# Second attention of a two-layer perceiver: an earlier place for some queries and weight splits, score waits by half, and another order of its last steps

### What does this kernel compute?

```python
q_hk = (hidden_q @ Wq.T).reshape(b, s, H, K)
q_big = einsum('bshk,hkq->bshq', q_hk, w_kc_q)
kv_rope = kv_c * cos + rotate_half(kv_c) * sin
q_r = einsum('bshq,hqr->bhsr', q_big, W_qr)
k_r = einsum('bld,hdr->bhlr', kv_rope, W_kr)
attn = softmax(einsum('bhsr,bhlr->bhsl', q_r, k_r))
ctx_c = einsum('bhsl,bld->bhsd', attn, kv_rope)
ctx_lat = einsum('bhsd,hkd->bshk', ctx_c, w_kc_kv)
out = ctx_lat.reshape(b, s, H * K) @ Wo.T
x = x + out          # then: x + L1_attn(layernorm(x)), x + L1_ffn(layernorm(x))
```

### What was edited?

In each of the first three groups' step 6 (the last step that makes queries of the next group), ScalarE casts the queries before the other work of the step, and VectorE makes their low parts directly after that step's row maximum; in groups 1 and 2 it moves the context's low part to after the next step's maximum, and the low part of the fourth output weight `wo2` to its own step. In step 3 VectorE makes the low part of the first folded weight `w3` before the row maximum instead of after it. The scores of a group's first sequence wait for the queries of two heads before each half of the product, instead of for all four before the first. The last three steps are reordered: the transposes `ptr` come earlier, `y3` of tile 1 between two of them, and the contexts `cc` 3 before `y3` of tile 2; VectorE's additions of tiles 0 and 1 move with them. The arithmetic is the same.

```diff
 psum_plan:
-    order += [("y3", G1 - 1, 2), ("cc", G1 - 1, 3), ("T4", 0), ("T4", 1), ("y3", G1 - 1, 3)]
+    order += [("cc", G1 - 1, 3), ("y3", G1 - 1, 2), ("T4", 0), ("T4", 1), ("y3", G1 - 1, 3)]
 attention_step(n):
     g, s = n // NB, n % NB
+    last = G1 - 1
+    if n >= NB * G1 - 1:
+        return {NB * G1 - 1: [("sc", last, NB - 1), ("ptr", last, NB - 3)],
+                NB * G1: [("ptr", last, NB - 2), ("y3", last, 1), ("ptr", last, NB - 1), ("cc", last, 2)]}.get(n, [])
 TensorE:
             def scores(g, b):
-                if b == 0:
-                    for h in range(HG):
-                        pe.wait_ge(*emptied(("qp", g, h)))
                 o = begin(("sc", g, b))
                 for i in (0, 1):
+                    if b == 0:
+                        for h in (2 * i, 2 * i + 1):
+                            pe.wait_ge(*emptied(("qp", g, h)))
                     last = three(...)
...
+            contexts(G1 - 1, 3)
             output(G1 - 1, 2)
-            contexts(G1 - 1, 3)
 ScalarE, rounding_order(n):
-                return order
+                return sorted(order, key=lambda x: x[0] != "qp") if n % NB == 6 else order
 VectorE:
-            own = [(G1 - 1, 2), (G1 - 1, 3)]
+            own = [(G1 - 1, 2), (G1 - 1, 3)] + [(g, 3) for g in range(1, G1 - 1)]
...
                     if x[0] == "sc":
+                        if n == 3:
+                            fold_low1(("w3", 1, 0))
                         dve.wait_ge(*full(x))
                         dve.tensor_reduce(... ALU.max, negate=True).then_inc(max_made, 1)
...
                         if n == 3:
-                            for y in attention_step(1)[1:]:
-                                fold_low1(y)
+                            fold_low1(("w3", 1, 1))
+                        if n % NB == 7 and 0 < n // NB < G1 - 1:
+                            output_low(attention_step(n - 1)[-1])
+                        into = [y for y in attention_step(n) if y[0] == "qp"] if n % NB == 6 else []
+                        for y in into:
+                            fold_low1(y)
...
+                        if n == NB * G1 - 1:
+                            add_to_x(("y3", G1 - 1, 0), 0)
+                            x_stats(0)
...
                     elif x[0] == "cc":
-                        output_low(x)
+                        if n % NB != 6 or not 0 < n // NB < G1 - 1:
+                            output_low(x)
                     elif x[0] == "y3":
-                        if x[1:] != (G1 - 1, 1):
+                        if x[1:] != (G1 - 1, 0):
                             add_to_x(x, x[2])
-                        if x[1:] == (G1 - 1, 0):
-                            x_stats(0)
-                    elif n > 1 and (x[0] != "wo2" or x[1:] in own):
+                        if x[1:] == (G1 - 1, 1):
+                            x_stats(1)
+                    elif n > 1 and x not in into and (x[0] != "wo2" or x[1:] in own):
                         fold_low1(x)
-                if n == NB * G1:
-                    add_to_x(("y3", G1 - 1, 1), 1)
-                    x_stats(1)
```

More of the change, by code:

```diff
@@ L1923, in _ @@
                             dve.reciprocal(mxs[:, u + 4:u + 6], mxs[:, u + 2:u + 4]).then_inc(recip_made, 1)
-                        low(ptw[b % 4][:, 1, :, :].rearrange("p k n -> p (k n)"), x, ptw_high, n - 1,
+                        low(ptw[b % 4][:, 1, :, :].rearrange("p k n -> p (k n)"), x, ptw_high, NB * x[1] + b + 1,
                             ptw[b % 4][:, 0, :, :].rearrange("p k n -> p (k n)"))
                     elif x[0] == "cc":
-                        output_low(x)
+                        if n % NB != 6 or not 0 < n // NB < G1 - 1:
+                            output_low(x)
                     elif x[0] == "y3":
-                        if x[1:] != (G1 - 1, 1):
+                        if x[1:] != (G1 - 1, 0):
                             add_to_x(x, x[2])
-                        if x[1:] == (G1 - 1, 0):
-                            x_stats(0)
-                    elif n > 1 and (x[0] != "wo2" or x[1:] in own):
+                        if x[1:] == (G1 - 1, 1):
+                            x_stats(1)
+                    elif n > 1 and x not in into and (x[0] != "wo2" or x[1:] in own):
                         fold_low1(x)
-                if n == NB * G1:
-                    add_to_x(("y3", G1 - 1, 1), 1)
-                    x_stats(1)
             def mixed_added(t):
```

### What did one profiled run look like?

One profiled execution on the slowest core, in us unless ns is written; L12 is line 12 of the kernel. 1 busy time (PEld: TensorE's weight loads), 2 busy tenths in 40 slices (PEclk: granted clock), 3 DMA queues, 4 the chain that ended last, 5 costly groups with the idle time before them and its releaser, 6 DMA issues.

```text
span 550.5 us, 7737 instructions
## 1 busy us (share of the span) xinstructions
PE 532.3 (97%) x2890; PEld 428.7 (78%) x2890; DVE 360.2 (65%) x710; ACT 281.3 (51%) x518; POOL 166.6 (30%) x200
## 2 busy tenths in 40 slices
PE   6999999999999999999999989989999999999997
PEld 3666787867788876788787778779987888878875
DVE  5888469878879985665574578779767353575400
ACT  5786623497855247554454463544245554763200
POOL 5213630503755033222121136200022433596000
PEclk9999999999999999999999999999999999999999
DMA  8504324260070304204020020301004341210011
GB/s 329 231 2 154 124 105 154 76 229 2 0 296 1 130 35 158 100 1 163 1 97 1 0 96 1 144 2 54 1 1 188 143 147 68 61 46 0 1 38 38
DMA packets 8100, 47.08 MB, mean 86 GB/s; under 512 B 896, under 2 KB 1280, under 8 KB 5120
## 3 DMA queue, kind: packets, MB, share of 16 engines
q1 hardware_dynamic: 8064, 46.59, 22.8%
HBM read 45.54 MB, written 1.05 MB: 85 GB/s over the span
## 4 chain that ended last, share of the span: by engine, by line
PE 71%; DVE 18%; ACT 7%; issue 2%; POOL 1%; DMA 1%; DVEq 0%; ACTq 0%
PE bank L486 13%; PE bank L488 12%; PE bank L487 12%; PE bank L583 2%; PE bank L498 2%; PE bank L824 2%; PE bank L865 2%; PE bank L1082 2%; PE bank L1080 2%; PE bank L1081 2%; PE bank L1049 2%; PE bank L1051 2%; PE bank L1050 2%; DVE CONST L1550 1%; PE bank L571 1%
## 5 line engine op out<-in xcount | busy, mean ns | idle before, releaser
L2166 POOL TENSOR_SCALAR PW<-PW,CONST 128x256 f32<-128x256 f32 x64 | 29.8, 479 | 115.2 <-DVE CONST L1923 106.9
L2087 POOL TENSOR_TENSOR RING<-STG,RING 128x512 fp32r<-128x512 f32 (+1 forms) x27 | 32.0, 1214 | 74.6 <-DVE NX L1576 40.3
L2022 DVE TENSOR_TENSOR STG<-STG,bank 128x512 f32<-128x512 f32 x33 | 22.5, 685 | 42.1 <-ACT STG L1482 42.1
L1414 ACT ACTIVATE PW<-bank,CONST 128x256 f32<-128x256 f32 x32 | 15.2, 474 | 46.8 <-DVE CONST L1905 46.7
L486 PE MATMUL bank<-XT,RING 128*128 128x512 f32 (+1 forms) x104 | 37.5, 360 | 0.2 <-issue 0.2
L487 PE MATMUL bank<-XT,RING 128*128 128x512 f32 (+1 forms) x104 | 37.1, 357 | 0.0
L488 PE MATMUL bank<-XT,RING 128*128 128x512 f32 (+1 forms) x104 | 37.1, 357 | 0.0
L1482 ACT ACTIVATE STG<-bank 128x512 f32<-128x512 f32 x33 | 19.7, 597 | 28.0 <-PE bank L488 14.7
L721 PE MATMUL bank<-FCT,XT 128*128 128x512 f32 x128 | 31.2, 396 | 0.4 <-DVE X L1723 0.2
L749 PE MATMUL bank<-PJT,HT 128*128 128x512 f32 x128 | 30.4, 394 | 0.9 <-ACT HB L1304 0.7
L486 PE MATMUL bank<-WO,CC 128*128 128x512 f32 x64 | 26.6, 416 | 2.3 <-DVE CC L1523 1.3
(11 more groups left out here) (330 smaller groups left out, 1616.8 us busy)
## 6 DMA issues: line engine op xcount, KB each, us to landing
STG<-in_queries SPq DMA_DIRECT2D x4, 2176.0 KB, 9.0
STG<-in_mlp SPq DMA_DIRECT2D x11, 704.0 KB, 4.2
STG<-in_values SPq DMA_DIRECT2D x4, 1280.0 KB, 6.3
STG<-in_fc SPq DMA_DIRECT2D x4, 1024.0 KB, 5.9
STG<-in_pj SPq DMA_DIRECT2D x4, 1024.0 KB, 4.9
STG<-in_fold_qk SPq DMA_DIRECT2D x1, 2048.0 KB, 9.8
STG<-in_fold_vo SPq DMA_DIRECT2D x1, 2048.0 KB, 7.4
WDF<-in_wd SPq DMA_DIRECT2D x2, 1024.0 KB, 7.4
```

The lines of the kernel that those rows point to most:

```text
L2022: dve.tensor_tensor(hh[k % 2], sg[k % 2], bank[bank_of[x] + 1][:, :], ALU.mult).then_inc(*freed(x))
L2087: last = pool.tensor_tensor(dst[:, s], raw[:, s], high[:, s].bitcast(F32), ALU.subtract)
L2166: last = pool.tensor_scalar(pw[:, b % 4, i, :], pw[:, b % 4, i, :], mxs[:, u + 4 + i:u + 5 + i], 1.0, ALU.mult, ALU.mult)
```

### How fast was the old version?

| what | value |
|---|---|
| time, median of 3 runs (lowest to highest) | 552.73 us (552.39 to 553.16) |
| profiled execution: its time, its span | 552.34 us, 550.5 us |
| TensorE matmul (PE), busy | 532.3 us, 97% |
| TensorE weight load (PEld), busy | 428.7 us, 78% |
| VectorE (DVE), busy | 360.2 us, 65% |
| ScalarE (ACT), busy | 281.3 us, 51% |
| GpSimd (POOL), busy | 166.6 us, 30% |
| chain that ended last, by engine | PE 71%, DVE 18%, ACT 7% |

### Faster or slower?

The edit saved 0.75% of the run time.

| what | before | after |
|---|---|---|
| time, median of 4 runs beside each other | 552.56 us (552.11 to 553.16) | 548.14 us (548.01 to 548.26) |
| ratio, 95% interval | | 0.9925 [0.9913, 0.9937] |
| profiled execution: its time, its span | 552.34, 550.5 us | 548.24, 546.4 us |

A forecast was written before the change was run, and what follows sets the result against it. TensorE was taken to bound the stage, with only idle moments to win: 1.5 + 0.55 + 0.3 + 1.2 = 3.55 us, less 0.35 for new waits, gives 3.2 us, so 549.5 us; range 548.6 to 551.2 us.

The forecast's parts named there:

- whatever stops TensorE costs its length: Whole stage: TensorE runs nearly without a gap, so whatever holds it up costs its full length; six idle moments total 4.14 us.
- 1.5 of 1.59 us of listed idle at the passage: Third to fourth group: queries' cast and low parts drawn forward, output weight following, win back about 1.5 us.
- 1.2 of 1.42 us in the last steps: Last steps: contexts of pair 3 fill the wait before tile 2's output, giving VectorE time for normalisation; 1.2 us won.
- The tenths taken off in the last steps: Last steps: the last transposed probabilities come earlier and may wait some tenths for their scaling, so 1.2 of 1.42 us counted.
- The deduction of 0.35 us for new waits: Whole change: 0.35 us taken off the 3.55 us sum for new small waits, leaving 3.2 us.
- the wait by halves: Before the first scores: one half of the first product runs during the wait for queries; 0.3 us won.
- the earlier split of the folded weight: Before the fifth scores: split ahead of one row maximum frees the bank some 0.6 us sooner; 0.55 us won.
- The way to a slower end: Three passages: queries' casts on ScalarE delay the softmax, TensorE waits; 6.3 us lost against 3.55 won, 555.5 us; slower 0.04.

### Why was the prediction right in kind and too small?

**The main cause** of the 4.4 us is that two groups of waits of TensorE went: at the passage from the third to the fourth group of heads (0.92 us listed on the queries, 0.67 on an output weight), and in the last three steps (0.96 us on a context, 0.46 on the normalised tokens). With the work of each group's step 6 alone put back (casts and low parts of the queries, low parts of a context and of an output weight), TensorE lost 2.07 us at that passage and the kernel took 549.77 us; with the last steps alone put back, it lost 1.65 us there and the kernel took 549.71 us, beside 552.32 us for the kernel before on that chip and a ratio of 0.9925 for the whole change. Of the 2.07 us the output weight's place alone makes 0.94. The forecast named these places, the direction and the mechanism; the time of 548.14 us lies below its range of 548.6 to 551.2 us.

**What failed is the size of the terms: idle moments were taken at their listed length and then rounded down.** The forecast held that whatever stops TensorE costs its length, and counted 1.5 of 1.59 us of listed idle at the passage and 1.2 of 1.42 us in the last steps. The starts of the same instructions in the traces before and after gave 2.09 and 1.60 us. The tenths taken off in the last steps for transposed probabilities that wait for their scaling did not come; no such wait is in the trace there. A wait is listed from the end of the row before it, and the next instruction would have started before that end: four transposes are a row of 0.60 us, but the instruction behind them starts after 0.36 us when nothing holds it. The missing 0.24 us comes with each wait behind such a row; behind other rows it is less (0.80 us listed gave 0.82 us). With only the place of the output weight put back, the trace shows it by itself: 0.70 us listed, 0.94 us lost.

**The deduction of 0.35 us for new waits** was too small. Two new waits came, both in the first group, 0.19 us on the scaled probabilities and 0.31 us on the second part of the folded weight; in the starts they took back 0.31 and 0.46 us.

**The first group came out right by luck.** The forecast counted 0.85 us there, 0.3 for the wait by halves and 0.55 for the earlier split of the folded weight, and 0.85 less the deduction is 0.50. The starts gave 0.41 and 0.82 us, more than counted, and the new waits took 0.77 us of it: 0.46 us was left. With both changes put back it was 0.37 us (548.69 us in one run). Scores that start 0.41 us earlier were followed by transposed probabilities that started no earlier, and the fifth scores, 0.82 us earlier, by transposes that waited 0.31 us for a bank that the weight's second part still held. An early start is only worth what the next wait leaves of it.

The balance: 0.59 us was missing at the passage and 0.40 in the last steps; 0.14 at the second group's first scores, a wait too short to be listed, was not foreseen; the first group with the deduction was 0.04 too high. That is 3.2 + 1.1 = 4.3 us.

**The way to a slower end**, casts of the queries holding the softmax back by about 2 us at each of three passages, did not come true: ahead of the fourth group the exponential of that step started at 319.45 instead of 319.82 us, while the step's scores themselves started 0.48 us earlier, so the casts cost it 0.1 us; the scaling of its probabilities started at 321.27 instead of 321.14 us, took 0.93 us and was done before TensorE came to them at 322.65. The danger lay on the other side. With VectorE's new order and ScalarE's old one, VectorE stood 2.05 us waiting for the casts, TensorE 1.73 us at each of two passages for a bank that the output weight held, the granted clock fell to half for some 7 us behind the first, and the kernel took 555.44 us, more than before the change; the one execution of ten with the clock at 1.000 throughout took 551.28 us, less than before it.

### What carries over to other kernels?

Where an engine is busy 97% of the time, lay the starts of its instructions in two traces side by side: the steps of that difference give what each part is worth, while listed waits leave out the overlap that a wait also destroys (0.02 to 0.27 us each here), and the shortest waits are not listed at all. When one engine's list is reordered around a value that another makes, move the maker's place in its list too: the new order on VectorE alone cost 3.1 us over the changed kernel in the one execution at full clock and 7.3 us in the median, more than the whole change won. ScalarE's new order alone was not run. A start won early counts only if nothing later in the chain, a bank above all, ends where it ended before.

### What did the runs show of the hardware?

In the kernel with VectorE's new order and ScalarE's old one, the granted clock fell from 1.00 to 0.50 (2.4 to 1.2 GHz) about 2 us after a single wait of 1.73 us in an otherwise dense stretch, and stayed there for some 6.8 us (282.8 to 289.6 us of the span), costing 3.2 us in addition to the wait. Nine of ten executions of that kernel have a mean clock of 0.993 or 0.994, one has 1.000; one of 13 of the kernel before has 0.996, so a lower mean is not bound to this order. A second wait of the same listed length in the same execution, at 328.71 us, had no such effect, nor had the 0.92 and 0.67 us waits close together in the kernel before. The Trainium skill, "TensorE: Matmul & The Clock Gate", section "What's actually happening", says that the clock knows two states and that activity releases the faster one. The two levels here agree; nothing run here shows which waits bring the fall.
